# Own keys, values and slot tables inside the first attention instead of in a block ahead of it

## The chip, the cores and the metric

The kernel runs on one Trainium2 chip, on all 8 of its cores, one program on each core with its own share of the data. Each core has a matrix engine (PE, with its weight loads shown as PEld), a vector engine (DVE), a scalar engine (ACT), GpSimd (POOL) and SyncE (SP), which here only issues DMA transfers. The engines run their own instruction lists in order and wait for each other on semaphores. The metric is device microseconds (us) of the slowest core, from one launch to its end.

## The reference

Four layers follow each other on x of 32 batches x 128 rows x 1024, with a context of the same shape:

```
x = x + L0_xattn(layernorm(x), ctx, ctx)   # 8 heads of 64, softmax of q over the head's width, of k over n
x = x + L0_ffn(layernorm(x), ...)          # top 8 of 256 slots; gate from var(x) against the mean over ALL rows
x = x + L1_xattn(layernorm(x), ctx, ctx)   # 32 query heads, 8 key/value heads: k = ctx @ Wk, v = ctx @ Wv
x = x + L1_ffn(layernorm(x), sign, scale)

# in L0_ffn
query = h @ Wq.T;  rq = query @ Wr.T;  rk = aux_keys @ Wr.T
router_scores = rq @ rk.T / sqrt(48) + log_rel
aux_out = (softmax weights) @ aux_values @ Wvd.T @ Wvu.T
norm_var = log1p(var(h)) / mean(log1p(var(h)))
```

The mean over all rows is why every core runs the first attention over all 32 batches, although it owns only 4 of them (OWN = 4) and does the later layers for those 4 alone.

## The kernel before

The program has four blocks, and between two blocks all engines meet at a barrier.

**Opening block** (`own_keys_and_ffn_weights`). It makes the keys and values of the second attention for the core's own 4 batches: SP loads the transposed context and Wk, Wv in 8 slices each, ACT rounds each slice to a high part (lines 236, 238), DVE takes the low part (258, 261), and PE adds three products for each slice and batch (`product`, lines 89 to 91: high x high, low x high, high x low), 96 matmuls of 128x512 into 4 banks `kv_ps`. ACT copies the banks out (244) and SP stores them to `kv_scratch`. Then come the slot tables of the first feed-forward layer: `aux_keys @ Wr.T` and its product with Wr (lines 276, 285), and `aux_values @ Wvd.T` (280, 16 matmuls). The same block's SP queue, through `Opening.load`, also loads what the first attention starts with.

**First attention** (`layer0_attention`), 32 batches i. For one batch: `high_ctx` (ACT, 631) and `low_ctx` (POOL, 465) split the context; `make_k` (PE, 4 tiles t, 6 matmuls each) writes keys into the one `k_bank`; `max_k` (DVE, 727), `exp_k` (ACT, 646) and `turn_k` (DVE, 733) follow, and `make_k` of tile t + 1 waits for `exp_k` of tile t. `shuffle_k` (SP, 433) then issues 16 DMAs of 128 KB that turn the blocks into `k_expT`, and `add_to_c` (PE, 563, 8 steps) needs all of them. On the query side `row_stats` (DVE, 719), `row_scale` (POOL), `make_xn` (ACT, 636 and 638), `low_xn` (POOL), `make_q` (PE, into `q_wide`), `less_max` (DVE, 738 and 741), `exp_q` (ACT, 651), `invert_sum` (DVE, 747), `norm_q` (POOL, 488), `turn_q` (PE, 571), `copy_q` (ACT, 660 and 661), `low_q` (POOL, 496). Both meet in `copy_c` (ACT, 666), `mix_heads` (PE, 582), `scale_mix` (ACT, 676), `low_mix` (POOL), `make_out` in two halves (PE, 12 matmuls each), `take_out` (ACT, 689 and 690), `sum_squares` (PE, 601), `floor_norm` (DVE, 764), `inverse_norm` (POOL, 506), `spread_norms` (PE, 609), `scale_out` (DVE, 769), `add_x` (POOL, 511) and `see_x1` (DVE, 774).

The order of work on each engine is fixed by the table `AT`: every piece has a tick in a batch of 32 ticks, and each engine's list is written by going through the ticks, so that a tick sets only the order within its own engine. Batches overlap: while queries of batch i run, keys of batch i + 1 are made. The names `make_vo` (PE, line 528) and `copy_vo` (ACT, 696) are a small product of two weights needed by the first `mix_heads`.

**Then** `layer0_ffn_layer1_heads` and `layer1_out_and_ffn`, which load `kv_scratch`, the slot tables and x1 back.

Of the kernel before, what the change touches and what calls it, by code (L numbers as in the profile page):

```python
# [137 lines left out]
class Opening:  # L138


    N_WEIGHTS = 6

    def __init__(self, nc, tiles, sems):
        def sb(name, shape, dt=F32):
            return tiles.enter_context(nc.sbuf_tensor(f"a_{name}", shape, dt))

        def sem(name):
            return sems.new(nc.semaphore(f"a_{name}"))

        self.k_blocks = sb("k_blocks0", [P, BLOCKS, T0, QUAD])  # L150
        self.wqT, self.wkT = (self.k_blocks[:, 8 * n:8 * n + HD0 // P].rearrange("p b t i -> p (b t i)") for n in range(2))
        self.bo, self.g = sb("bo", [P, 1]), sb("g", [P, 1])
        self.x, self.ctxT = sb("x0", [P, DM]), sb("ctxT0", [P, KT, P])
        self.ctx_raw, self.ctx_low = [], []
        for r in range(2):
            with nc.sbuf_tensor(f"a_ctx_raw{r}", [P, DM], F32) as raw:
                self.ctx_raw.append(raw)
            self.ctx_low.append(sb(f"ctx_lo{r}", [P, DM], F32R))

        self.k_expT = sb("k_expT1", [P, KT, HD0])  # L160
        self.wv_rows = self.k_expT[:, 0].rearrange("p (t c) -> p t c", c=P)
        self.woT = self.k_expT[:, 1].rearrange("p (t o) -> p t o", o=P)
        self.weights_loaded, self.x_loaded, self.ctxT_loaded = sem("weights_loaded"), sem("x_loaded0"), sem("ctxT_loaded0")
        self.ctx_loaded = [sem(f"ctx_loaded{r}") for r in range(2)]

    def load(self, sp, w):
        sp.dma_start(self.ctx_raw[0][:, :], w["ctx_4096"][0]).then_inc(self.ctx_loaded[0], 16)
        sp.dma_start(self.x[:, :], w["x"][0]).then_inc(self.x_loaded, 16)
        for tile, source in ((self.wkT, w["L0_xattn_WkT"]), (self.wqT, w["L0_xattn_WqT"]),
                             (self.wv_rows, w["L0_xattn_Wv"].rearrange("(t p) c -> p t c", p=P)),  # L170
                             (self.woT, w["L0_xattn_WoT"]), (self.bo[:, :], w["L0_xattn_bo"].rearrange("(p a) -> p a", a=1)),
                             (self.g[:, :], w["L0_xattn_g"].rearrange("a p b -> p (a b)"))):
            sp.dma_start(tile, source).then_inc(self.weights_loaded, 16)
# [1843 lines left out]
```

## Time and profile before

| | |
|---|---|
| median of 3 runs | 1421.62 us (1418.71 to 1608.69) |
| the profiled execution's own time | 1419.56 us |
| its span, slowest core (core 1) | 1417.6 us; the 8 cores from 1405.9 to 1417.6 |
| busy, core 1 | PE 1288.5 us (91%), DVE 1140.3 (80%), POOL 986.3 (70%), ACT 942.5 (66%) |
| DMA | 156.57 MB, mean 110 GB/s |

A span runs from the first to the last instruction of a core. All rows are of core 1, in us from the span's start. "Busy" of PE is modelled, so 100% means that it had no gap, not that it is at its peak; the granted clock is 1.00 at 2.4 GHz and 0.50 at 1.2 GHz. In a row of the timeline a bracket gives the idle time of the engine ahead of the instruction and who ended it.

### The profile page before, as it was taken

The page shows a single profiled execution, that of the slowest core. Times are in us where ns is not written, and L with a number is a line of the kernel's source. Part 1 is how long each engine was busy: PE and PEld are TensorE (multiplying, and loading weights), DVE is VectorE, ACT ScalarE, POOL GpSimd, SP SyncE. Part 2 cuts the span into 40 slices and gives each one's busy share as a digit, 9 for nine tenths or more (in the row PEclk, how much of TensorE's full clock was granted, in tenths as well). Part 3 has the DMA queues.
Part 4 walks back from the last instruction along what each step waited for, and adds up shares of the span by engine and source line. Part 5 has one row for each costly group of instructions (what it writes and reads, how often), then busy time and mean ns, then how long its engine had stood idle before and what let it go on. Part 6 is the DMA issues. An engine that isn't in the chain of part 4 may idle for free. (4 is left out here: it accounts for less than half of the span.)

```text
span 1417.6 us, 19445 instructions; the slowest of 8 cores (1405.9 to 1417.6 us)
## 1 busy us (share of the span) xinstructions
PE 1288.5 (91%) x6442; PEld 962.1 (68%) x6442; DVE 1140.3 (80%) x1581; ACT 942.5 (66%) x1569; POOL 986.3 (70%) x771
## 2 busy tenths in 40 slices
PE   7479999999999999999999999999993688983898
PEld 6257777777777777777777777777762466661686
DVE  3388999999999999999999999999863578984612
ACT  3357877878787887788787878878762446554410
POOL 0148999999999999999999999999893223222200
PEclk9789999999999999999999999999995599996899
DMA  8265554655454455454446545444502300155020
GB/s 259 78 148 120 154 129 120 134 130 123 107 146 105 105 126 129 117 118 135 105 108 131 128 111 134 119 105 101 120 19 82 119 30 16 38 172 193 0 74 30
DMA packets 170055, 156.57 MB, mean 110 GB/s; under 512 B 12130, under 2 KB 150180, under 8 KB 168676
## 3 DMA queue, kind: packets, MB, share of 16 engines
q1 hardware_dynamic: 169956, 155.33, 43.1%
q8 instruction: 52, 0.85, 0.2%
q14 instruction: 47, 0.39, 0.1%
HBM read 78.74 MB, written 9.44 MB: 62 GB/s over the span
## 5 line engine op out<-in xcount | busy, mean ns | idle before, releaser
L496 POOL TENSOR_TENSOR a_q_T_lo<-a_q_T_raw,a_q_T_hi 128x512 fp32r<-128x512 f32 x256 | 328.1, 1282 | 18.1 <-ACT a_q_T_raw L661 18.1
L563 PE MATMUL a_qT_and_c<-a_k_expT,a_ctxT 128*128 128x512 f32 x512 | 265.3, 600 | 0.7 <-DMA a_k_expT<-a_k_blocks 0.7
L488 POOL TENSOR_TENSOR a_q_sm<-a_q_sm,a_q_inv 128x1024 f32<-128x1024 f32 x128 | 243.8, 1905 | 7.2 <-DVE a_q_inv L751 7.1
L660 ACT CAST a_q_T_hi<-a_qT_and_c 128x512 fp32r<-128x512 f32 x256 | 150.4, 587 | 85.2 <-PE a_qT_and_c L571 82.4
L571 PEld LDWEIGHTS a_qT_and_c<-a_ident,a_q_sm 128*128 128x128 f32 x1024 | 125.6, 143 | 69.1 <-issue 61.2
L727 DVE TENSOR_REDUCE a_k_neg<-a_k_bank 128x1 f32<-128x1024 f32 x126 | 152.4, 1209 | 21.2 <-PE a_k_bank L91 21.2
L747 DVE TENSOR_REDUCE a_q_sum<-a_q_sm 128x16 f32<-128x1024 f32 x128 | 153.2, 1197 | 9.8 <-ACT a_q_sm L651 9.8
L741 DVE TENSOR_TENSOR a_q_sm<-a_q_wide,a_q_neg 128x1024 f32<-128x1024 f32 x128 | 156.7, 1225 | 4.5
L571 PE MATMUL a_qT_and_c<-a_ident,a_q_sm 128*128 128x128 f32 x1024 | 155.3, 274 | 3.9 <-ACT a_q_T_raw L661 3.9
L733 DVE STREAM_TRANSPOSE a_k_blocks<-a_k_exp 128x1024 f32<-128x1024 f32 x128 | 156.5, 1224 | 0.6 <-ACT a_k_exp L646 0.3
L646 ACT ACTIVATE a_k_exp<-a_k_bank,a_k_neg 128x1024 f32<-128x1024 f32 x126 | 142.3, 1130 | 16.1 <-DVE a_k_neg L727 16.0
L661 ACT COPY a_q_T_raw<-a_qT_and_c 128x512 f32<-128x512 f32 x256 | 152.9, 597 | 0.0
L738 DVE TENSOR_REDUCE a_q_neg<-a_q_wide 128x16 f32<-128x1024 f32 x128 | 148.7, 1162 | 1.6 <-PE a_q_wide L91 1.6
L89 PE MATMUL a_k_bank<-a_ctx_hi,a_wkT_hi 128*128 128x512 f32 x252 | 130.3, 517 | 16.7 <-ACT a_k_exp L646 11.9
L651 ACT ACTIVATE a_q_sm<-a_q_sm 128x1024 f32<-128x1024 f32 x128 | 137.2, 1072 | 8.8 <-DVE a_q_sm L741 8.8
L89 PE MATMUL a_q_wide<-a_wqT_hi,a_xn_hl_hi 128*128 128x512 f32 x256 | 111.8, 437 | 2.4 <-DVE a_q_sm L741 2.4
L563 PEld LDWEIGHTS a_qT_and_c<-a_k_expT,a_ctxT 128*128 128x128 f32 x512 | 89.1, 190 | 19.8 <-issue 6.9
L91 PE MATMUL a_q_wide<-a_wqT_hi,a_xn_hl_lo 128*128 128x512 f32 x256 | 101.7, 397 | 0.0
L91 PE MATMUL a_o_bank<-a_q_T_hi,a_mix_hl_lo 128*128 128x512 f32 x256 | 101.6, 397 | 0.0
L689 ACT ACTIVATE a_sq<-a_o_bank,a_bo 128x512 f32<-128x512 f32 x64 | 44.2, 690 | 86.0 <-PE a_o_bank L91 86.0
L90 PE MATMUL a_q_wide<-a_wqT_lo,a_xn_hl_hi 128*128 128x512 f32 x256 | 101.3, 396 | 0.0
L90 PE MATMUL a_o_bank<-a_q_T_lo,a_mix_hl_hi 128*128 128x512 f32 x256 | 101.1, 395 | 0.0
(267 smaller groups left out, 2961.2 us busy)
## 6 DMA issues: line engine op xcount, KB each, us to landing
a_k_expT<-a_k_blocks SPq DMA_DIRECT2D x512, 128.0 KB, 2.9
a_ctx_raw<-in_ctx_dram SPq DMA_DIRECT2D x32, 512.0 KB, 6.5
a_x<-in_x_dram SPq DMA_DIRECT2D x32, 512.0 KB, 5.7
a_ctxT<-in_ctx_T_dram SPq DMA_DIRECT2D x32, 512.0 KB, 4.7
b_wq_raw<-in_L_xattn_Wq_dram SPq DMA_DIRECT2D x8, 512.0 KB, 10.9
wo_raw<-in_L_xattn_Wo_dram SPq DMA_DIRECT2D x4, 1024.0 KB, 10.9
sign_raw<-in_L_ffn_sign_dram SPq DMA_DIRECT2D x4, 1024.0 KB, 19.7
kv_ctxT<-in_ctx_T_dram SPq DMA_DIRECT2D x8, 256.0 KB, 5.6
```

Source lines behind the costliest of these rows:

```text
L89: nc.tensor.matmul(out, lhs[0], rhs[0], start=first, stop=False)
L90: nc.tensor.matmul(out, lhs[0], rhs[1], start=False, stop=False)
L91: return nc.tensor.matmul(out, lhs[1], rhs[0], start=False, stop=last)
L488: nc.gpsimd.tensor_tensor(sm, sm, q_inv[n % 2][:, :].unsqueeze(2).to_broadcast([P, 2 * H0, D0]), ALU.mult).then_inc(q_normed, 1)
L496: nc.gpsimd.tensor_tensor(lo, raw, hi.bitcast(F32), ALU.subtract).then_inc(q_low, 1)
L563: nc.tensor.matmul(c_bank[:, :], ctxT[i % 2][:, m], k_expT[i % 2][:, m], start=(m == 0), stop=(m == KT - 1)).then_inc(c_step, 1)
L571: mm = nc.tensor.transpose(qT_bank[:, t * P:(t + 1) * P], q_sm[s // 2 % NPAIR][:, at:at + P], ident[:, :])
L661: nc.scalar.copy(raw, qT_bank[:, :]).then_inc(q_stored, 1)
L727: nc.vector.tensor_reduce(k_neg[:, t:t + 1], key_bank(i, t)[:, :], AX.X, ALU.max, negate=True).then_inc(k_maxed, 1)
L733: nc.vector.transpose(k_blocks[i % 2][:, :, t], k_exp[t % NKE][:, :].rearrange("p (b n) -> p b n", n=QUAD)).then_inc(k_turned, 1)
L741: nc.vector.tensor_tensor(q_sm[n % NPAIR][:, :].rearrange("p (h d) -> p h d", d=D0), qv, q_neg[n % 2][:, :].unsqueeze(2).to_broadcast([P, ...
L747: nc.vector.tensor_reduce(q_sum[n % 2][:, :], q_sm[n % NPAIR][:, :].rearrange("p (h d) -> p h d", d=D0), AX.X, ALU.add).then_inc(q_summed, 1)
```

## The change

The opening block and the class `Opening` are dropped. What they did is now issued inside the first attention.

At its start SP loads only the key weight, the first context, the first x and the query weight, and then goes through the table; `load_vo` (4 DMAs), the split of the query weight, `make_vo`, `copy_vo` and `scale_gain` are pieces of the table at batch 0, and `load_ffn` (the feed-forward weights) at tick 100. In the last batch (LAST = 31) the new pieces `load_own_ctxT` (2 MB, after the last key product), `load_wkv` (2 MB), `load_slots`, `high_wkv`, `high_own_ctxT` (ACT, 8 casts of 128x1024), `low_wkv`, `low_own_ctxT` (DVE, 8), `make_own_kv0` to `3` (PE, 24 matmuls each), `make_routes`, `make_slot_values`, `make_route` (PE), the copies on ACT and `store_own_kv` (SP) are issued; their tiles lie in memory of tiles that the last batch no longer uses (`beneath`), and their banks are `k_bank` and `q_wide`. The block now also ends with a wait for the four stores. Ticks of some old pieces move too.

```diff
 AT = {
+    "store_x1": 77, ..., "load_vo": -54, "load_ffn": 100, "load_own_ctxT": -27, "load_wkv": -20, "load_slots": -6,
+    "make_vo": -40, "make_own_kv0": 32, "make_own_kv1": 37, "make_own_kv2": 54, "make_own_kv3": 62, "make_routes": 69,
+    "make_slot_values": 72, "make_route": 73,
...
+        def issue_once(u, batch, *pieces):
+            for name, piece, *args in pieces:
+                if u == AT[name] + batch * BATCH:
+                    piece(*args)
...
+            def load_wkv():
+                shuffled(sp, LAST - 1)
+                for n, name in enumerate(("L1_xattn_Wk", "L1_xattn_Wv")):
+                    sp.dma_start(wkv_raw[:, :, n * KVD:(n + 1) * KVD],
+                                 w[name].rearrange("(j p) c -> p j c", p=P)).then_inc(own_loaded, 16)
+            def load_own_ctxT():
+                done(sp, k_ready, T0 * LAST + T0 - 1)
+                for b in range(OWN):
+                    sp.dma_start(own_ctxT_raw[:, b], ctxT_in[b]).then_inc(own_loaded, 16)
...
+            def make_own_kv(b):
+                bank = (k_bank if b < 2 else q_wide)[:, (b % 2) * HALF:(b % 2 + 1) * HALF]
...
+                pe.wait_ge(wkv_low, OWN)
+                pe.wait_ge(own_ctxT_low, b + 1)
+                for j in range(KT):
+                    mm = product(nc, bank, [m[:, b, j] for m in own_ctxT], [m[:, j] for m in wkv], j == 0, j == KT - 1)
+                mm.then_inc(own_kv_ready, 1)
...
+            def high_own_ctxT(b):
+                act.wait_ge(own_loaded, 16 * (OWN + 2))
+                shuffled(act, LAST)
+            def copy_own_kv(b):
+                act.wait_ge(own_kv_ready, b + 1)
...
             steps(step)
             for r in range(2):
                 sp.wait_ge(x1_stored[r], 16 * (OWN // 2))
+            sp.wait_ge(own_kv_stored, 16 * OWN)
...
-            own_keys_and_ffn_weights(nc, kv_sems, w, ffn_weights, opening, kv_dram)
-            layer0_attention(nc, attention_sems, w["x"], w["ctx_4096"], w["ctx_T"], opening, keep, x1_dram)
+        layer0_attention(nc, attention_sems, w, ffn_weights, keep, x1_dram, kv_dram)
```

How the order moves, at four places. Line numbers differ between the kernels; the names tell what is what.

SP at the end of the attention, before (L433 is `shuffle_k`, L425 and L420 load the transposed context and x of the last batch):

```order
L433 DMA a_k_expT<-a_k_blocks 32x8x128 x16
L425 DMA a_ctxT<-in_ctx_T_dram 128x1024
L420 DMA a_x<-in_x_dram 128x1024
L433 DMA a_k_expT<-a_k_blocks 32x8x128 x16
L296 UNCONDITIONAL_BRANCH
```

and of the change:

```order
L326 DMA a_k_expT<-a_k_blocks 32x8x128 x16
L318 DMA a_ctxT<-in_ctx_T_dram 128x1024
L313 DMA a_x<-in_x_dram 128x1024
L352 DMA a_own_ctxT_raw<-in_ctx_T_dram 128x1024 x4
L346 DMA a_wkv_raw<-in_L_xattn_Wk_dram 128x8x256
L346 DMA a_wkv_raw<-in_L_xattn_Wv_dram 128x8x256
L326 DMA a_k_expT<-a_k_blocks 32x8x128 x16
L360 DMA a_slot_tables<-in_L_ffn_keysT_dram 64x256
```

Six loads, 4 MB, now stand between the last batch's own loads and its 16 shuffle DMAs.

PE around the last `mix_heads` (L582 before, L556 of the change; L571 and L515 turn queries, L609 and L583 spread norms), before:

```order
L563 MATMUL a_qT_and_c<-a_k_expT,a_ctxT 128x512
L609 MATMUL a_o_bank<-a_ident,a_n_inv 128x128 x4
L571 MATMUL a_qT_and_c<-a_ident,a_q_sm 128x128 x4
L582 MATMUL a_o_bank<-a_vo,a_c_sb 64x128 x8
L609 MATMUL a_o_bank<-a_ident,a_n_inv 128x128 x4
L571 MATMUL a_qT_and_c<-a_ident,a_q_sm 128x128 x8
```

and of the change, from the last product of `make_own_kv0` to the first of `make_own_kv1`:

```order
L91 MATMUL a_k_bank<-a_wkv_hi,a_own_ctxT_lo 128x512
L515 MATMUL a_qT_and_c<-a_ident,a_q_sm 128x128 x4
L556 MATMUL a_o_bank<-a_vo,a_c_sb 64x128 x8
L583 MATMUL a_o_bank<-a_ident,a_n_inv 128x128 x4
L515 MATMUL a_qT_and_c<-a_ident,a_q_sm 128x128 x4
L89 MATMUL a_k_bank<-a_wkv_hi,a_own_ctxT_hi 128x512
```

The first group of 24 own products stands right after the last batch's L583 (spread of batch 30) and ahead of the turn that fed `mix_heads`; the second parts the last two turns.

PE at the block's end, of the change (before, the spread of norms, L609 x8, was PE's last):

```order
L91 MATMUL a_q_wide<-a_wkv_hi,a_own_ctxT_lo 128x512
L583 MATMUL a_o_bank<-a_ident,a_n_inv 128x128 x8
L533 MATMUL a_k_bank<-a_slot_tables,a_wr_and_wrT 48x256
L539 MATMUL a_k_bank<-a_slot_tables,a_slot_valuesT 128x64 x16
L546 MATMUL a_k_bank<-a_slot_tables,a_wr_and_wrT 64x256
L153 UNCONDITIONAL_BRANCH
```

The slot tables' products are now PE's last in the block.

ACT in every batch, after `copy_c` (L666 before, L680 of the change), before:

```order
L666 COPY a_c_sb<-a_qT_and_c 128x512
L651 ACTIVATE a_q_sm<-a_q_sm 128x1024
L660 CAST a_q_T_hi<-a_qT_and_c 128x512
L661 COPY a_q_T_raw<-a_qT_and_c 128x512
L646 ACTIVATE a_k_exp,a_k_sum<-a_k_bank,a_k_neg 128x1024
```

and of the change:

```order
L680 COPY a_c_sb<-a_qT_and_c 128x512
L665 ACTIVATE a_q_sm<-a_q_sm 128x1024
L660 ACTIVATE a_k_exp,a_k_sum<-a_k_bank,a_k_neg 128x1024
L674 CAST a_q_T_hi<-a_qT_and_c 128x512
L675 COPY a_q_T_raw<-a_qT_and_c 128x512
```

The exponential of a key tile has changed places with the copy of turned queries; PE's order within a batch is the same as before but for the new pieces.

## Rows read from the trace of the kernel before

**Rows 1.** Busy time by stage: stretch, length, PE, PEld, DVE, ACT, POOL, PEclk, DMA, GB/s

```profile
10.00:20.00 10.00, 10.00 (x42) 8.17 (x41) 8.07 (x12) 7.01 (x12) 0.00 (x0) 1.00 1.03 285
...
0.00:52.95 52.95, 30.76 (x149) 25.12 (x149) 12.32 (x18) 17.50 (x30) 3.65 (x13) 0.87 0.71 215
52.95:110.38 57.43, 42.37 (x140) 27.72 (x141) 46.39 (x50) 29.50 (x44) 24.67 (x21) 0.85 0.49 110
110.38:1030.60 920.22, 919.43 (x4771) 687.87 (x4770) 857.46 (x1099) 730.37 (x1223) 846.79 (x627) 1.00 0.51 122
1030.60:1056.43 25.83, 24.65 (x132) 17.21 (x131) 17.43 (x24) 16.89 (x32) 23.50 (x17) 1.00 0.03 6
1056.43:1081.73 25.30, 14.64 (x83) 11.59 (x81) 6.14 (x13) 8.04 (x17) 14.23 (x9) 0.77 0.00 0
```

**Rows 2.** Timeline of PE: start, length, what; opening block, then the first attention

```profile
12.57 0.39 PE L89 MATMUL kv_ps<-kv_wkv_hi,kv_ctxT_hl_hi 128*128 128x512 f32 x1
...
31.41 0.39 PE L91 MATMUL kv_ps<-kv_wkv_hi,kv_ctxT_hl_lo 128*128 128x512 f32 x1
...
32.28 3.79 PE L280 MATMUL kv_weights<-kv_wvdT,kv_slot_valuesT 128*128 128x64 f32 x32
...
46.17 2.08 PE L528 MATMUL a_o_bank<-a_k_expT 64*128 64x128 f32 x16 [9.54 <-POOL a_consts L457]
52.95 0.76 PE L89 MATMUL a_k_bank<-a_ctx_hi,a_wkT_hi 128*128 128x512 f32 x1 [4.69 <-POOL a_ctx_lo L465]
```

**Rows 3.** Timeline of ACT, the opening block's third cast and the attention's first

```profile
7.83 0.62 ACT L236 CAST kv_ctxT_hl_hi<-kv_ctxT 128x512 fp32r<-128x512 f32 x1 [0.73 <-DMA kv_ctxT<-in_ctx_T_dram]
...
49.25 1.06 ACT L631 CAST a_ctx_hi<-a_ctx_raw 128x1024 fp32r<-128x1024 f32 x1
```

**Rows 4.** Page, DMA issues: count, KB each, median us from issue to landing

```profile
a_ctx_raw<-in_ctx_dram SPq DMA_DIRECT2D x32, 512.0 KB, 6.5
...
a_ctxT<-in_ctx_T_dram SPq DMA_DIRECT2D x32, 512.0 KB, 4.7
```

**Rows 5.** Timeline of DVE while the attention fills

```profile
89.89 1.29 DVE L719 BATCH_NORM_STATS2 a_ln_stats<-a_x 128x6 f32<-128x512 f32 x2 [0.60 <-DMA a_x<-in_x_dram]
```

**Rows 6.** Timeline of PE in a steady batch: a key product, a turn of queries

```profile
407.62 0.80 PE L89 MATMUL a_k_bank<-a_ctx_hi,a_wkT_hi 128*128 128x512 f32 x1
...
422.58 0.60 PE L571 MATMUL a_qT_and_c<-a_ident,a_q_sm 128*128 128x128 f32 x4
```

**Rows 7.** Timeline of ACT in the same batch

```profile
404.71 1.12 ACT L646 ACTIVATE a_k_exp<-a_k_bank,a_k_neg 128x1024 f32<-128x1024 f32 x1
...
419.90 0.60 ACT L661 COPY a_q_T_raw<-a_qT_and_c 128x512 f32<-128x512 f32 x1
```

**Rows 8.** Timeline of the SP queue in the last batch and after the block

```profile
1004.00 0.33 SPq L425 DMA_DIRECT2D a_ctxT<-in_ctx_T_dram  x1
...
1019.27 10.53 SPq L433 DMA_DIRECT2D a_k_expT<-a_k_blocks  x16
...
1081.73 0.35 SPq L998 DMA_DIRECT2D b_bu<-in_L_ffn_bu_dram  x1
```

**Rows 9.** Timeline of PE from the last batch's first `add_to_c` to the block's end

```profile
1033.84 1.13 PE L563 MATMUL a_qT_and_c<-a_k_expT,a_ctxT 128*128 128x512 f32 x2
...
1056.69 0.63 PE L571 MATMUL a_qT_and_c<-a_ident,a_q_sm 128*128 128x128 f32 x4
1057.66 1.09 PE L582 MATMUL a_o_bank<-a_vo,a_c_sb 128*64 128x128 f32 x16 [0.35 <-DVE a_o L769]
...
1061.71 0.63 PE L571 MATMUL a_qT_and_c<-a_ident,a_q_sm 128*128 128x128 f32 x4 [1.94 <-ACT a_q_T_raw L661]
...
1074.73 1.97 PE L609 MATMUL a_o_bank<-a_ident,a_n_inv 128*128 128x128 f32 x8 [1.99 <-POOL a_n_inv L506]
```

**Rows 10.** Page, costliest groups: the DVE pass over 128x1024

```profile
L741 DVE TENSOR_TENSOR a_q_sm<-a_q_wide,a_q_neg 128x1024 f32<-128x1024 f32 x128 | 156.7, 1225 | 4.5
```

**Rows 11.** The stores of own keys and values: us from issue to landing

```profile
DMA to landing us min/median/max: 2.5/7.9/12.9
```

More of the change, by code:

```diff
@@ L135, in landed @@
         eng.wait_ge(sems[n % len(sems)], 16 * (n // len(sems) + 1))
[L138 to L173, printed above, removed]
-        sp.dma_start(self.ctxT[:, :, :], w["ctx_T"][0]).then_inc(self.ctxT_loaded, 16)
-        sp.dma_start(self.ctx_raw[1][:, :], w["ctx_4096"][1]).then_inc(self.ctx_loaded[1], 16)
@@ L289, in layer0_attention @@
-def layer0_attention(nc, sems, x_in, ctx_in, ctxT_in, opening, keep, x1_dram):
+def layer0_attention(nc, sems, w, ffn, keep, x1_dram, kv_dram):
     with ExitStack() as ctx:
@@ L384, in layer0_attention @@
         block = ctx.enter_context(nc.Block())
-        N_LOADS = opening.N_WEIGHTS
-        def count(piece):
-            return B * BATCH // EVERY.get(piece, BATCH)
+        LAST = B - 1
         def steps(step):
@@ L539, in make_k @@
                     cols = slice(half * HALF, (half + 1) * HALF)
[L540 removed]
+                    mm = product(nc, key_bank(i, t)[:, cols], [m[:, t * P:(t + 1) * P] for m in wkT[0:2]],
                                  [m[:, cols] for m in ctx_hl[i % 2]], True, True)
@@ L572, in turn_q, with make_routes, make_slot_values, make_route @@
                 mm.then_inc(q_turned, 1)
+            def make_own_kv(b):
+                bank = (k_bank if b < 2 else q_wide)[:, (b % 2) * HALF:(b % 2 + 1) * HALF]
+                if b < 2:
+                    done(pe, k_exped, T0 * LAST + T0 - 1)
+                else:
+                    done(pe, q_less, B * KT // 2 - 1)
+                pe.wait_ge(wkv_low, OWN)
[3 more added lines that the diff above has]
+                mm.then_inc(own_kv_ready, 1)
+            def make_routes():
+                pe.wait_ge(tables_loaded, 16 * 9)
+                pe.wait_ge(own_kv_copied, 1)
+                nc.tensor.matmul(k_bank[0:RDIM, 0:SLOTS], wrT, keysT, start=True, stop=True).then_inc(slot_product, 1)
+            def make_slot_values():
+                pe.wait_ge(own_kv_copied, 2)
+                for half in range(SLOTS // P):
+                    for t in range(KT):
+                        mm = nc.tensor.matmul(k_bank[:, HALF + half * BOT:HALF + (half + 1) * BOT],
+                                              slot_valuesT[:, t, half * P:(half + 1) * P], wvdT[:, t],
+                                              start=(t == 0), stop=(t == KT - 1))
+                mm.then_inc(slot_product, 1)
+            def make_route():
+                pe.wait_ge(routes_copied, 1)
+                nc.tensor.matmul(k_bank[0:BOT, 0:SLOTS], wr, slot_routes, start=True, stop=True).then_inc(slot_product, 1)
             def mix_heads(i):
@@ L618, in step @@
                       ("make_q", make_q_pair), ("sum_squares", sum_squares))
+                issue_once(u, 0, ("make_vo", make_vo))
+                issue_once(u, LAST, ("make_own_kv0", make_own_kv, 0), ("make_own_kv1", make_own_kv, 1),
+                           ("make_own_kv2", make_own_kv, 2), ("make_own_kv3", make_own_kv, 3),
+                           ("make_routes", make_routes), ("make_slot_values", make_slot_values),
+                           ("make_route", make_route))
             steps(step)
@@ L682, in take_out @@
                 done(act, out_made, 2 * i + half)
+                if i == 0 and half == 0:
+                    act.wait_ge(vo_loaded, 16 * 4)
                 if half == 0:
@@ L767, in scale_out @@
                 o = o_sb[i % 2][:, half * HALF:(half + 1) * HALF]
+                if i == 0 and half == 0:
+                    dve.wait_ge(s_gain, 1)
                 done(dve, n_spread, 2 * i + half)
```

300 lines of the change are left out of this document (157 added, 143 removed), and 9 rows, old and new, of the table AT.

## The prediction

> **What bounds the kernel now.** I read the page first, then the busy time by stage, then the timelines of PE, ACT and DVE at both ends of the first attention. The stage table [rows 1] is to show four things. From 110.38 to 1030.60 us, 30 batches from one copy of the context to the next, PE has 919.4 of 920.2 us busy at full clock: 30.7 us a batch, bound by PE alone. The opening takes 52.95 us before the attention's first key product, and its PE is busy for 30.8 of them with work that nothing in the attention waits for. The fill, to 110.38, has 15 us of PE idle, and the end of the block, from 1056.43 to 1081.73, has PE busy for 14.6 of 25.3 us at a mean clock of 0.77. So own work done in the opening is all on the path, and at the block's end it would meet an engine with some 10 us idle and some slow. The later blocks are not touched: block two starts with SP's first load at 1081.73 [rows 8], and I carry everything behind it over unchanged.
>
> **Opening, removed.** The attention's first key product starts at 52.95 [rows 2], 3.70 us after ACT begins to cast the first context at 49.25 [rows 3], the cast and POOL's low part. Of the change, the same chain starts when the first context has landed. It is the second DMA that SP issues, so 768 KB are in by then. In the opening block ACT's third cast, at 7.83, waited for the fourth DMA, when 256+128+128+256 = 768 KB were in [rows 3]. Its packets were smaller; in steady batches a 512 KB load at the head of its group lands 4.7 us after issue and the third of a group after 6.5 [rows 4], which with an issue near 1.2 us gives 5.9 and 7.7. I take 7.5: first key product at 11.2, **-41.8 us** (-43.4 with 5.9, -41.4 with 7.8). The query weight, the next context and the four DMAs of `load_vo` come 0.5 to 9 us later and are used 7 us or more behind that product.
>
> **Fill, +1.5 us.** `make_vo` (2.08 us of PE [rows 2]) moves between two key products, where the chain key, maximum, exponential, key is serial; by the waits there I keep 1 us of it. DVE now does `row_stats` ahead of a key maximum: in batch 1 that first waits for x, to 89.89, then takes 1.3 us [rows 5], so that the maximum which had run ahead of it comes 3 us later; PE's following waits absorb two thirds. The two overlap partly. Bounds: -1 (the reordering brings the queries forward) and +4 (both in full, 2.1 + 3.2 less what PE idles).
>
> **Steady batches, 0.** PE's order is unchanged, and PE has no gap, so only a new wait of PE counts. Two moved pieces come near one. The copy of turned queries on ACT ended at 420.50 [rows 7] and now has an exponential of 1.1 us ahead of it: 421.6, while PE's next turn, which waits for it, starts at 422.58 [rows 6]. The exponential at 404.71 [rows 7] now stands behind a copy of 0.93 us and ends at 406.8; PE's next key product starts at 407.62 [rows 6]. Both keep 0.8 us or more. `see_x1`, `row_stats`, `low_ctx` and `add_x` shift DVE and POOL by 1.2 to 2.4 us inside margins of 2.6 us and more.
>
> **Shuffle of the last batch, +0.3 us.** Behind the loads at 1004.00 SP now issues 4 MB, and only then the 16 shuffle DMAs, which still wait for DVE until 1019.27 [rows 8]. 5.2 MB must pass. At the 285 GB/s of the opening block's small packets, from 10 to 20 us [rows 1], they would be through 18 us after 1005, at 1023; a context row is a packet of 4 KB and should come faster, so I take 1020.5. The shuffles were issued over 10.5 us, to 1029.8; some 2.6 us later the last has landed, near 1032.4, and PE's first `add_to_c` is at 1033.84 [rows 9]. A backlog of 1.3 us fits in 1.4. Bounds: 0, and +2.5 with 1023. By the Trainium skill, "DMA: Bandwidth & Descriptors", section on queues, rings and completion order, each DMA engine consumes the descriptors of one issuer's ring in order, so that the shuffles cannot overtake the loads; a rule against this change. The same page gives an HBM limit of some 358 GB/s for a core, by which the loads would take 14.6 us, an estimate from that page, and the wait would be nil.
>
> **Casts and low parts in the last batch, 0.** 8 casts of 1.06 us on ACT (the form at 49.25 [rows 3]) and 8 DVE passes of about 1.2 us (the nearest form [rows 10]) are 8.5 and 9.8 us, into 25.83 us in which ACT has 16.9 and DVE 17.4 busy [rows 1]. They fit: ACT 25.4, DVE 27.2 with the next stage's first microseconds to spare. Following the two orders by hand, the low part that `make_own_kv0` needs is ready near 1055.6, and PE gets there at 1056.69. If that cover is gone, each us is a us of PE.
>
> **Block's end.** PE now goes on where the row at 1056.69 stands [rows 9]. A 128x512 product of this kind takes (31.41 - 12.57) / 83 = 0.227 us [rows 2], so one `make_own_kv` takes 5.45. The small pieces are taken by the distance between starts, 0.1 to 0.2 us under their busy time. In order: own0 5.45; turn 0.44; `mix_heads` 1.03; spread 0.48; turn 0.50; own1 5.45; turn 0.44; two halves of `make_out` 24 x 0.23 = 5.50; own2 5.45, which covers `take_out`; `sum_squares` 1.84; own3 5.45, which covers `floor_norm` and POOL's inverse (PE idled 1.99 there [rows 9]); spread 1.1; routes 0.6; slot values 3.7 [rows 2]; route 0.6. That is 38.0 us: PE ends at 1094.7, with no gap, so at full clock. Beside it `scale_out`, `add_x` and `see_x1` of the last batch need no more than the 7.0 us from the spread's start at 1074.73 to block two [rows 8, 9]; the spread now starts at 1088.7, so they end by 1095.7, not last. Last is now the store of the fourth own tile: `copy_own_kv3` stands behind `scale_route` on ACT, which waits for PE's last product: 0.4 + 0.6 + semaphores 0.1, to 1095.8; issue 0.35, landing 2.5 to 2.9 with an idle queue ([rows 11], the least); the barrier 0.4. Block two starts at 1099.2 instead of 1081.73: **+17.5 us**. Bounds: +14 if the store and ACT's tail are quicker and the products before the spread overlap more, and +27.5 to +31 if nothing is covered (96 x 0.227 + 3.7 + 1.7 = 27.2, and the store's 3.5).
>
> **The sum.** -41.8 + 1.5 + 0 + 0.3 + 17.5 = -22.5 us. The profiled execution took 1419.56 us with a span of 1417.6; so 1395.1 and, with the 1.96 around it, **1397 us**. That execution lies 2.06 below the median of 1421.62, so against the median the gain reads as 24.6 us, 1.7%; about 2% (28.4 us, 1393.2) is what a measurement of this kernel can tell from no change.
>
> **Rivals.**
> *The end costs its full price (0.17).* PE's added 27 us are not covered because the low parts come late or because the clock drops. For it: before, the clock fell to a mean of 0.77 in just that stretch [rows 1], after waits of 0.35 and 1.94 us at 1057.66 and 1061.71 [rows 9]. Against: both waits lie behind own products now. At +28 the time is 1407.5; if half of the 120 large products ran at 1.2 GHz, 60 x 0.23 = 14 us more, 1411. By the Trainium skill, "TensorE: Matmul & The Clock Gate", what is actually happening, the throttled state is the default and activity releases it, so a gapless end should keep its clock.
> *Everything falls well (0.16).* First context at 5.9, fill -1, end +14: -30.1, 1389 us. This is the case of faster by over 2%; it needs 4 of those 7.6 us.
> *Steady batches get a wait (0.08).* The two margins of 0.8 and 1.0 us are gone, say because ACT starts the pair later than in the batch I read. Each 0.1 us of PE wait costs 3.1 us over 31 batches: 0.25 gives 1405; from 0.73 us a batch on, the change is slower than before, and from 1.7 on by over 2%.
> *The shuffles wait in the ring (0.05).* If the 5.2 MB pass at 138 GB/s or less, as a queue shared by 8 cores might, the last batch's context steps come 23 us late and the change brings nothing; at the 215 GB/s that the opening's stage averaged [rows 1], they end at 1029.4, some 9 us late less 1.4, and the time is 1405.
> *Own work is done but the opening isn't shorter (0.02):* the first products wait for something else, as the load of `load_vo`. 1415 to 1439 us, the second being 1397 + 42.
> *As worked out (0.52),* with 1392 to 1402 as its own range.
>
> **How the numbers follow.** The likeliest gives 1397. The range 1389 to 1408 takes the quick case and the full price of the end, and leaves out the 1411, most of the shuffle case beyond 9 us and the slow cases, together under 0.2. Faster by over 2% is the quick case and the lower edge of the likeliest: 0.20. Slower by over 2% needs over 53 us against this sum: 0.02. Within 2%: 0.78.
>
> **What would show it.** In the changed kernel's trace: the first key product at 10.5 to 11.5 us; a first copy of the context (110.38 before) near 70, and 30 batches in 920 us between copies, with PE at full clock; the last batch's first `add_to_c` without a wait on `a_k_expT`; `make_own_kv0` not waiting for DVE; PE without gap from there to the last slot product, 38 us, at clock 1.00; block two 1081.73 - 22.5 = 1059 us after the start; and the last wait of the block on the store. It is wrong if PE waits in steady batches, or if the gap-free end isn't one.

## The result, and the profile after

The changed kernel takes **1401.55 us** (median of 4, 1400.52 to 1404.51), the kernel before beside it 1421.62 (median of 3, 1418.71 to 1423.38). In some executions of any kernel here the cores of one die, or some of them, show a lower granted clock and take longer; times, ratios and cores given below are of the others. The ratio is 0.9865, with a 95% interval of 0.9837 to 0.9892: 1.35% less time, an interval clear of 1, but less than the 2% at which a change counts here as faster. The forecast was 1397 us and a range of 1389 to 1408. Against the median the gain is 20.1 us, where 24.6 were forecast. The span of the slowest core went from 1417.6 (core 1) to 1399.7 us (core 4), by 17.9 us where 22.5 were forecast.

Busy time by stage of the changed kernel, core 4, with the columns of [rows 1]: opening to the first key product, fill to the first copy of the context, 30 batches, the last batch, and from its copy to block two.

```profile
0.00:11.00 11.00, 0.00 (x0) 0.00 (x0) 0.69 (x1) 3.56 (x4) 3.33 (x12) 1.00 0.75 202
11.00:68.56 57.56, 42.68 (x156) 28.41 (x157) 46.25 (x51) 30.43 (x46) 24.98 (x22) 0.91 0.59 125
68.56:990.40 921.84, 921.05 (x4771) 687.84 (x4770) 871.98 (x1099) 732.58 (x1222) 846.57 (x627) 1.00 0.57 127
990.40:1022.70 32.30, 27.36 (x132) 18.92 (x131) 22.59 (x28) 24.21 (x39) 24.54 (x16) 0.89 0.30 77
1022.70:1064.63 41.93, 38.51 (x215) 31.59 (x213) 11.07 (x18) 11.21 (x25) 17.74 (x10) 0.97 0.07 26
```

Beside [rows 1] the stages read: 52.95 became 11.0; the fill 57.43 became 57.56 (57.52 from 11.04); the 30 batches 920.22 became 921.84; the last batch 25.83 became **32.30**; the end 25.30 became 41.93; and from block two on 335.87 (1417.6 - 1081.73) became 335.07 (1399.7 - 1064.63). The fourth stage is 6.5 us longer, where the forecast had 0.3: most of what is missing from the gain went there.

PE and ACT of the opening, the same core, by start and length (the rows that answer to [rows 2, 3]):

```profile
11.04 0.77 PE L89 MATMUL a_k_bank<-a_ctx_hi,a_wkT_hi 128*128 128x512 f32 x1 [11.04 <-POOL a_ctx_lo L404]
```

```profile
7.36 1.04 ACT L645 CAST a_ctx_hi<-a_ctx_raw 128x1024 fp32r<-128x1024 f32 x1 [2.44 <-DMA a_ctx_raw<-in_ctx_dram]
```

The first key product starts at 11.04 us, 3.68 after the cast that waited for the first context's load.

SP's queue in the last batches (start and length of the issues), then the landings of the own loads (KB each, median us from issue to landing), then PE (answering to [rows 8, 4, 9]):

```profile
963.81 0.33 SPq L318 DMA_DIRECT2D a_ctxT<-in_ctx_T_dram  x1
964.18 0.43 SPq L313 DMA_DIRECT2D a_x<-in_x_dram  x1
964.66 2.59 SPq L352 DMA_DIRECT2D a_own_ctxT_raw<-in_ctx_T_dram  x4
967.29 0.59 SPq L346 DMA_DIRECT2D a_wkv_raw<-in_L_xattn_Wk_dram  x1
967.92 6.53 SPq L346 DMA_DIRECT2D a_wkv_raw<-in_L_xattn_Wv_dram  x1
979.52 14.05 SPq L326 DMA_DIRECT2D a_k_expT<-a_k_blocks  x16
```

```profile
a_own_ctxT_raw<-in_ctx_T_dram SPq DMA_DIRECT2D x4, 512.0 KB, 10.3
a_wkv_raw<-in_L_xattn_Wk_dram SPq DMA_DIRECT2D x1, 1024.0 KB, 15.7
a_wkv_raw<-in_L_xattn_Wv_dram SPq DMA_DIRECT2D x1, 1024.0 KB, 19.4
```

```profile
997.86 2.04 PE L507 MATMUL a_qT_and_c<-a_k_expT,a_ctxT 128*128 128x512 f32 x2 [4.15 <-issue]
```

The second weight load lands at 967.92 + 19.4 = 987.3 us, 8 us into the shuffles. Issuing the 16 shuffles takes 14.05 us instead of 10.53. The last of them is issued at 993.0 and lands 4.8 us later (before, at 1029.2 and 2.6 us later):

```profile
L326 SPq DMA_DIRECT2D a_k_expT<-a_k_blocks x1: 615/615/615, 993.0 to 993.0; - x1
DMA to landing us min/median/max: 4.8/4.8/4.8
```

PE stands for 4.15 us ahead of the last batch's first `add_to_c`; its first products after that run at half clock (2.04 us for two that take 1.02 to 1.13 otherwise, [rows 9]). The profile puts the wait down to "issue"; the last shuffle lands at 997.8 us, just ahead of the 997.86 at which PE goes on.

ACT and SP at the end of the block:

```profile
1056.95 0.36 ACT L632 COPY a_slot_tables<-a_k_bank 48x256 f32<-48x256 f32 x1 [12.28 <-PE a_k_bank L533]
1057.22 0.58 ACT L624 COPY a_own_kv<-a_q_wide 128x512 f32<-128x512 f32 x1
...
1061.24 0.38 ACT L636 ACTIVATE ffn_route<-a_k_bank 64x256 f32<-64x256 f32 x1 [0.31 <-PE a_k_bank L546]
1061.52 0.57 ACT L624 COPY a_own_kv<-a_q_wide 128x512 f32<-128x512 f32 x1
```

```profile
1041.61 20.83 SPq L364 DMA_DIRECT2D kv_scratch<-a_own_kv  x4
1064.63 0.34 SPq L1043 DMA_DIRECT2D b_bu<-in_L_ffn_bu_dram  x1
```

The last thing in the block is, as forecast, `copy_own_kv3` behind `scale_route`, its store (issued until 1062.44) and the barrier. What the forecast did not look at stands above it: `copy_own_kv2`, whose product gave way to PE's next instruction at 1047.99, waits until 1057.22 behind `copy_routes`.

### The profile page after: what moved, and what is told of

Read it like the earlier page. It is cut to its first block and busy times, and to the rows that moved or that the text cites. A ratio compares the mean times of both kernels' runs of the same rounds, so it can differ in the third digit from the quotient of the medians.

```text
span 1399.7 us, 19396 instructions; the slowest of 8 cores (1388.8 to 1399.7 us)
## 1 busy us (share of the span) xinstructions
PE 1284.0 (92%) x6442; PEld 957.8 (68%) x6442; DVE 1153.0 (82%) x1573; ACT 942.0 (67%) x1561; POOL 990.5 (71%) x771
## 5 line engine op out<-in xcount | busy, mean ns | idle before, releaser
L515 PEld LDWEIGHTS a_qT_and_c<-a_ident,a_q_sm 128*128 128x128 f32 x1024 | 125.6, 143 | 67.4 <-issue 59.0
L515 PE MATMUL a_qT_and_c<-a_ident,a_q_sm 128*128 128x128 f32 x1024 | 155.4, 274 | 2.0 <-ACT a_q_T_raw L675 2.0
L507 PEld LDWEIGHTS a_qT_and_c<-a_k_expT,a_ctxT 128*128 128x128 f32 x512 | 89.8, 191 | 24.3 <-issue 11.1
L91 PE MATMUL a_k_bank<-a_ctx_hi,a_wkT_lo 128*128 128x512 f32 x252 | 101.2, 402 | 0.0
L90 PE MATMUL a_k_bank<-a_ctx_lo,a_wkT_hi 128*128 128x512 f32 x252 | 100.6, 399 | 0.0
## 6 DMA issues: line engine op xcount, KB each, us to landing
wo_raw<-in_L_xattn_Wo_dram SPq DMA_DIRECT2D x4, 1024.0 KB, 11.2
```

The costliest lines, as they stand in the source:

```text
L90: nc.tensor.matmul(out, lhs[0], rhs[1], start=False, stop=False)
L91: return nc.tensor.matmul(out, lhs[1], rhs[0], start=False, stop=last)
L507: nc.tensor.matmul(c_bank[:, :], ctxT[i % 2][:, m], k_expT[i % 2][:, m], start=(m == 0), stop=(m == KT - 1)).then_inc(c_step, 1)
L515: mm = nc.tensor.transpose(qT_bank[:, t * P:(t + 1) * P], q_sm[s // 2 % NPAIR][:, at:at + P], ident[:, :])
```

## The cores, stage by stage

The last batch differs by core, so one core's rows are no measure of it. This table, in us, is worked out from the timelines of all eight cores of the profiled executions: means over the cores, least and most in brackets.

| kernel (profiled executions) | last batch | its copy to block two | block two to the end | span, mean / slowest |
|---|---|---|---|---|
| before (1) | 25.8 (25.8 to 25.8) | 24.3 (23.7 to 25.7) | 331.5 | 1410.7 / 1417.6 |
| changed (3) | 29.4 (27.15 to 32.5) | 41.95 | 332.3 | 1393.9 / 1399.7 to 1400.9 |
| behind (1) | 28.4 (27.9 to 30.2) | 48.9 | 332.8 | 1399.8 / 1405.1 |
| other_ring (1) | 32.7 (30.7 to 33.8) | 41.9 | 333.4 | 1397.9 / 1403.2 |
| kv_first (2) | 28.9 (27.15 to 32.2) | 39.15 | 333.5 | 1391.3 / 1395.4, 1396.9 |
| ctx_behind (1) | 27.2 (27.1 to 27.5) | 42.0 | 335.2 | 1394.4 / 1399.3 |
| both of these (2) | 27.2 (27.1 to 28.3) | 39.2 | 334.3 | 1390.6 / 1394.8, 1395.8 |
| half (1) | 29.1 (27.2 to 32.0) | 31.6 | 332.7 | 1383.7 / 1389.6 |
| no_own (1) | 26.0 (25.8 to 26.4) | 31.4 | 335.3 | 1382.6 / 1388.2 |

The 30 batches ahead of it take 921.8 to 922.0 us on every core of each (920.2 before).

The runs were made in three groups, on chips numbered 4, 7 and 4 again, and the kernel before took another time in each (medians 1424.3, 1433.9 and 1420.8 us), so only edits of one group are compared with one another. Medians in us: in the first group the changed kernel (run again) 1401.99, behind 1406.83, other_ring 1403.8, kv_first 1397.29; in the second ctx_behind 1399.67, ctx_behind_kv_first 1397.28, half 1392.32, no_own 1388.09; in the third the changed kernel 1402.19, kv_first 1401.04, both 1397.10, both with the old due times 1397.7.

## Experiment 1: what keeps the last shuffles

The changed kernel once more, as the yardstick (again).

> The changed kernel once more, beside the edits of it. Its profiled execution so far had 30 batches of 30.9 us on every core, and then a last batch, between the last two copies of the context, of 27.2 to 32.3 us by core (25.8 before on each). Both theories of that spread expect it again with other cores on the slow end: 0.984 to 0.989 of before, last batch 27 to 33 us.

It came as expected on the spread (27.16 to 31.54 us, on other cores than before), with a median of 1401.99 us. Core 3 had a wait of 0.1 us, core 6 one of 3.6 us. The wait isn't tied to a core.

**behind**: the weights' loads behind the shuffles, counted on a semaphore apart, and the casts and low parts of two of the own contexts ahead of theirs (the entries of the table that change).

```diff
-    "load_wkv": -20,
-    "high_wkv0": -1, "high_wkv1": 5, "high_wkv2": 8, "high_wkv3": 11,
-    "high_own_ctxT0": 17, "high_own_ctxT1": 17, "high_own_ctxT2": 22, "high_own_ctxT3": 26,
-    "low_wkv0": -1, "low_wkv1": -1, "low_wkv2": 6, "low_wkv3": 16,
-    "low_own_ctxT0": 16, "low_own_ctxT1": 22, "low_own_ctxT2": 29, "low_own_ctxT3": 31,
+    "load_wkv": -14,
+    "high_wkv0": 11, "high_wkv1": 17, "high_wkv2": 18, "high_wkv3": 22,
+    "high_own_ctxT0": 5, "high_own_ctxT1": 8, "high_own_ctxT2": 26, "high_own_ctxT3": 27,
+    "low_wkv0": 16, "low_wkv1": 22, "low_wkv2": 23, "low_wkv3": 29,
+    "low_own_ctxT0": 6, "low_own_ctxT1": 9, "low_own_ctxT2": 31, "low_own_ctxT3": 32,
```

> Two of the four MB of own loads (the weights) go behind the last batch's 16 shuffles on SP, and the casts of the own contexts ahead of those of the weights. Theory A, the last shuffles queue behind the own loads' packets: with 2 MB instead of 4 ahead of them, and those issued 15 us earlier than the first shuffle, their landing goes back to what it was before, PE's wait ahead of the first add_to_c (4.15 us on the slowest core) is gone on every core, the last batch takes 26 to 27.5 us on all eight, the span falls by 4 to 6 us: 0.982 to 0.984 of before. Theory B, the shuffles are late for something that the loads don't cause (other cores' traffic, DVE's turns): the last batch keeps 27 to 32 us and the time stays at 0.9865. Rival C, the weights now land too late: own0 waits for their low parts at 1034, and the time is equal or worse although the wait is gone.

PE, core 4 of that run:

```profile
1016.29 0.65 PE L583 MATMUL a_o_bank<-a_ident,a_n_inv 128*128 128x128 f32 x4
1022.36 0.77 PE L89 MATMUL a_k_bank<-a_wkv_hi,a_own_ctxT_hi 128*128 128x512 f32 x1 [5.42 <-issue]
1022.92 0.63 PE L90 MATMUL a_k_bank<-a_wkv_lo,a_own_ctxT_hi 128*128 128x512 f32 x1
```

Theory A and rival C together. The wait ahead of the first `add_to_c` fell to 0 to 0.48 us on all eight cores, so it is the loads that make it. The last batch still took 27.9 to 30.2 us, more than the 26 to 27.5 expected: in the new order of the casts PE waited for the copy of turned queries (1.4 us at once on core 4, 0.4 otherwise). And the weights' low parts, which DVE made until 1022.3, now held `make_own_kv0` for 5.42 us and left PE at half clock (0.63 us for a product of 0.40): the end went from 41.95 to 48.9 us, and the kernel is 4.8 us slower than the changed one. A wait was moved, not removed.

**other_ring**: the same loads, issued by ACT, with the same due times and waits.

```diff
-                    sp.dma_start(own_ctxT_raw[:, b], ctxT_in[b]).then_inc(own_loaded, 16)
+                    act.dma_start(own_ctxT_raw[:, b], ctxT_in[b]).then_inc(own_loaded, 16)
...
-                    sp.dma_start(wkv_raw[:, :, n * KVD:(n + 1) * KVD],
+                    act.dma_start(wkv_raw[:, :, n * KVD:(n + 1) * KVD],
```

> The same 4 MB at the same places in the order, but issued by ACT's queue instead of SP's. Theory A1, order within SP's own queue: shuffles no longer stand behind the loads, PE's wait ahead of the last batch's first add_to_c goes to under 1 us, last batch 26 to 28 us on all cores, time 4 us less than the changed kernel's, less up to 1 us for six issues on ACT. Theory A2, the shared DMA engines and memory bandwidth: the bytes are the same and overlap the shuffles as before, so the wait stays at 1 to 5 us and the time as it is.

Core 3 of that run: the issues of ACT's queue, SP's, and PE.

```profile
967.96 0.88 ACTq L604 DMA_DIRECT2D a_own_ctxT_raw<-in_ctx_T_dram  x2
...
974.39 0.60 ACTq L598 DMA_DIRECT2D a_wkv_raw<-in_L_xattn_Wv_dram  x1
```

```profile
978.44 16.21 SPq L326 DMA_DIRECT2D a_k_expT<-a_k_blocks  x16
```

```profile
998.73 2.04 PE L496 MATMUL a_qT_and_c<-a_k_expT,a_ctxT 128*128 128x512 f32 x2 [6.18 <-issue]
```

A1 is refuted. On a queue of their own the shuffles are issued no faster (11.7 to 16.2 us) and PE waits 3.8 to 6.2 us. One thing differs besides the queue: ACT comes to its issues 3 to 7 us later than SP did, so more was outstanding when the shuffles began; that may account for the longer wait, but not for there being one. What the shuffles share with the loads is the DMA engines and the way to memory. The Trainium skill, "DMA: Bandwidth & Descriptors", queues, rings and completion order, says that a DMA engine takes packets from its rings in turn; a second ring then buys no more than a share of the same engine. The waits of 3.8 to 6.2 us agree with that.

**ctx_behind**: the own contexts' loads behind the shuffles, the weights ahead as they were and counted on a semaphore apart (`wk_loaded`), so that their casts don't wait for the contexts.

```diff
-    "load_own_ctxT": -27
+    "load_own_ctxT": -14
...
```

> Mirror of the run behind: the two MB of own contexts go behind the last shuffles, the weights keep their place and their early casts. The contexts' casts stand late in ACT's order anyway (from 1012 us). Theory A (bytes in flight delay the shuffles): as in behind, PE's wait ahead of the last batch's first add_to_c is 0 to 0.5 us on every core (1 to 4.7 in the changed kernel), the last batch 27.2 to 28.1 us, and, since own0's low parts come as early as in the changed kernel, block two follows 42 us behind the last copy: 2 to 5 us less than the changed kernel on the cores that waited. Theory B (it is the half that was issued last ahead of the shuffles, here the weights, that is in their way): waits of 1 to 3 us stay.

Theory A in the main. The last batch took 27.14 to 27.17 us on seven cores (27.53 on core 5, whose wait of 1.65 us is above the 0.5 expected) and block two followed 42.0 us behind the copy: in this order the late half is one whose casts come late anyway. The weights then land like this (core 0 of the run pair2, which has the same loads; 15.7 and 19.4 us above):

```profile
a_wkv_raw<-in_L_xattn_Wk_dram SPq DMA_DIRECT2D x1, 1024.0 KB, 9.7
a_wkv_raw<-in_L_xattn_Wv_dram SPq DMA_DIRECT2D x1, 1024.0 KB, 12.3
```

So 2 MB pass ahead of the shuffles nearly without a wait, 4 MB do not. But the mean span of this run is no shorter (1394.4 against 1393.9): the stretch behind block two took 335.2 us in the mean of the cores.

## Experiment 2: what the end of the block costs

**half** leaves out 4 of the 8 contraction tiles of each own tile.

```diff
-                for j in range(KT):
+                for j in range(4):
...
```

> Leaves out half of the own key and value products (4 of the 8 contraction tiles: 48 of 96 products of 128x512), everything else as in the changed kernel, so own_kv is wrong by that. Theory P, PE sets the end gapless: the distance from the last copy of the context to block two (41.92 us) falls by the full 48 x 0.227 = 10.9 us, to 31.0. Theory Q, own products are by half under waits of the end's own chain (mixing, taking out, norms: PE idled 10 us in that stage before): the first half is nearly free, the fall is 6 to 9 us, and PE shows the waits of before again behind make_out and sum_squares.

31.6 us from the copy to block two, 10.3 less than 41.95 for 48 products (10.9 by the row's rate): theory P, nearly in full. PE still has no wait there but one of 0.6 to 0.7 us.

**no_own** leaves out the other half too, but for one stand-in product for each tile, and the own loads, casts and low parts.

> Leaves out the own work almost whole: no own loads, no casts, no low parts, one product in place of 24 for each own tile; copies, stores, the slot tables and their products stay. It prices the moved own work in its new place, all in one. By the working of the prediction: no wait ahead of the first add_to_c and a last batch of 25.83 us as before (if the casts and low parts cost the last batch 1.3 us, as its least value of 27.16 in the changed kernel suggests), block two 42 - 92 x 0.227 x (0.65 to 1) = 21 to 28 us behind the last copy, 25 as before being the likeliest with the slot products inside, and 1378 to 1384 us. If the last batch stays at 27.2, its extra 1.3 us have another cause than the casts.

The end did not shorten further: 31.4 us, where I expected 21 to 28. PE, core 5 of that run:

```profile
1021.29 0.63 PE L515 MATMUL a_qT_and_c<-a_ident,a_q_sm 128*128 128x128 f32 x4 [1.69 <-ACT a_q_T_raw L672]
...
1028.83 1.95 PE L572 MATMUL a_o_bank<-a_ones,a_sq 128*128 128x1 f32 x16 [1.12 <-ACT a_o L703]
...
1032.76 1.97 PE L580 MATMUL a_o_bank<-a_ident,a_n_inv 128*128 128x128 f32 x8 [1.65 <-POOL a_n_inv L445]
1034.66 1.09 PE L530 MATMUL a_k_bank<-a_slot_tables,a_wr_and_wrT 64*48 64x256 f32 x2
1035.67 7.09 PE L536 MATMUL a_k_bank<-a_slot_tables,a_slot_valuesT 128*128 128x64 f32 x32
```

and its busy time by stretch (columns as above):

```profile
1028.00:1034.00 6.00, 3.52 (x23) 3.21 (x24) 0.54 (x5) 1.54 (x4) 1.65 (x1) 0.85 0.14 49
1034.00:1040.00 6.00, 6.00 (x27) 4.88 (x25) 2.89 (x6) 0.84 (x2) 2.35 (x1) 0.50 0.12 44
```

Without own products PE waits again as in [rows 9] (1.69, 1.12, 1.65 us), the granted clock falls from 1.00 to 0.50, its lower level, and the slot values take 7.09 us instead of 3.79. So of the 92 products that no_own leaves out 44 are free: they fill waits and keep the clock. The 48 that half leaves out cost nearly their full price. Half of the own products in the same place is as quick as none. What no_own has at the end beyond the kernel before (31.4 against 24.3 us) is the slot tables at the lower clock, four single products, and the copies and stores.

The last batch fell to 26.0 us in the mean, so nearly all of the 1.3 us by which the least of it had grown (27.15 against 25.83) comes from the own casts, low parts or loads. PE's waits narrow it down. PE's waits in the last batch of core 3 of the run again, a core without a wait for shuffles, then DVE and POOL there:

```profile
PE a_qT_and_c L515 <- ACT a_q_T_raw L675: 1.2, 3, 0.4
PE a_q_wide L89 <- DVE a_q_sm L780: 1.0, 1, 1.0
```

```profile
995.73 4.75 DVE L746 TENSOR_TENSOR a_wkv_lo<-a_wkv_raw,a_wkv_hi 128x1024 fp32r<-128x1024 f32 x2
```

```profile
997.11 4.51 POOL L435 TENSOR_TENSOR a_q_T_lo<-a_q_T_raw,a_q_T_hi 128x512 fp32r<-128x512 f32 x2
```

```profile
L746 DVE TENSOR_TENSOR a_wkv_lo<-a_wkv_raw,a_wkv_hi x4: 1210/1866/2509, 995.7 to 1012.6; 128x1024 fp32r<-128x1024 f32 x4
```

The first wait is there before the change too, and in no_own; the second is new, 1.0 us for `less_max`, which stands on DVE behind two low parts. Those took 4.75 us, 2.4 each, where the fastest of the four took 1.21; POOL's two beside them took 4.51 us instead of the usual 2 x 1.28. Laid end to end, two of 1.21 and two of 1.28 are 5.0 us, so the durations are those of instructions that took turns. By the Trainium skill, "SBUF — State Buffer", who interferes with whom, a DVE instruction with both inputs in SBUF contends with a GpSimd instruction that reads SBUF; the durations agree. That it is this alone which makes the 1.3 us is inferred from the wait, not tried.

The same wait shows what a late shuffle costs. These are PE's waits in the last batch of two more cores, each with a last batch of 27.15 us: core 2 of the changed kernel, which waits for the shuffles, and core 0 of ctx_behind, which does not.

```profile
PE a_qT_and_c L507 <- issue: 1.0, 1, 1.0
PE a_q_wide L89 <- DVE a_q_sm L780: 1.1, 1, 1.1
```

On every core with a last batch of 27.13 to 27.17 us, in whatever run, the two waits add up to 0.9 to 1.1 us. So the first 1.0 us of a wait for the shuffles costs nothing: PE would have waited that long for `less_max` a little later. A longer wait also costs clock. In the first execution of the changed kernel core 3 waited 3.0 us, kept a granted clock of 1.00 and took 28.9 us; core 4 waited 4.15 us, had a mean of 0.89 and took 32.3 us: 1.15 us more of waiting, 3.4 us more of time.

**kv_first**: the copies of own tiles 2 and 3 on ACT ahead of `copy_routes`.

```diff
-    "copy_own_kv2": 62, "copy_own_kv3": 83, "copy_routes": 60, "store_own_kv2": 57, "store_own_kv3": 82
+    "copy_own_kv2": 60, "copy_own_kv3": 61, "copy_routes": 62, "store_own_kv2": 56, "store_own_kv3": 58
```

> On ACT the copies of the third and fourth own tile go ahead of copy_routes, and their stores on SP accordingly. If the block ends on the fourth tile's store (copy behind scale_route, issue, landing, then the barrier), the store is out some 5 us earlier, the block ends with scale_route, and block two starts about 2.5 us sooner after the last copy of the context: 39.5 instead of 41.97 us. If the end is the x1 chain or PE's last product alone, nothing moves: 41.9. By time this is 0.18%, at the edge of what the rounds tell; the distance from copy to block two is read from the trace.

ACT, core 5 of the run kv_first2:

```profile
1051.30 0.59 ACT L624 COPY a_own_kv<-a_q_wide 128x512 f32<-128x512 f32 x1 [6.75 <-PE a_q_wide L91]
...
1057.02 0.38 ACT L636 ACTIVATE ffn_route<-a_k_bank 64x256 f32<-64x256 f32 x1 [0.31 <-PE a_k_bank L546]
1057.66 2.33 ACT L1312 CAST b_uq_high<-ffn_uq_raw 128x2560 fp32r<-128x2560 f32 x1 [0.27 <-PEq L153]
```

39.1 to 39.2 us on every core: the store was the end, worth 2.8 us, and now `scale_route` is, with block two's first cast 0.6 us behind its start.

## Experiment 3: a better version, and the steady batches

> ctx_behind and kv_first together. kv_first alone gave 39.15 us from the last copy of the context to block two (41.92 in the changed kernel), on every core. If the two savings lie in different stretches they add: last batch 27.2 to 28.1, then 39.2, and 1393 to 1395 us, 0.7 to 1% under the changed kernel. If the wait removed was partly hidden by the slower end, less than 3 us under kv_first.

The two savings lie in different stretches, and in their stretches they add: last batch 27.3, then 39.2 us. By time it is 1397.28, 2.4 under ctx_behind, and less than I expected.

The comparison within one group of runs:

> The changed kernel again, as the yardstick of the three edits on this chip: about 1402 us, last batch 27 to 32 us by core, block two 41.9 us behind the last copy of the context.

> kv_first again on the same chip as the changed kernel. It was 5.1 us under it by time where its trace shows 2.8 us at the end of the block. If only the 2.8 us are real: 1399 us. If the whole 5 us come again: 1397.

> Both edits, on the same chip as the changed kernel and kv_first. The traces so far gave a last batch 1 to 3 us shorter in the mean, and then a later stage (block two to the end) that took 334 to 335 us in the mean of the cores instead of 331.6 to 333.6. If the cores' wait in the last batch is simply removed: 1394 to 1395 us, 2 to 3 under kv_first. If it is given back when all cores start block two's loads nearly together (within 3.5 us instead of 5.5 to 6): 1397, equal to kv_first.

The changed kernel 1402.19 (ratio to before 0.9868, 0.9854 to 0.9883); kv_first 1401.04 (0.9859, 0.9845 to 0.9874); both **1397.10** (0.9834, 0.9821 to 0.9848). Both together beat the changed kernel by 5.1 us, with intervals that don't overlap. kv_first was 4.7 us under the changed kernel in the first group and 1.2 here, while its traces show the same 2.8 us on both: the slowest core's time moves by some 2 us with who waits, and the mean of the cores says it better (1391.3 against 1393.9).

The mean of the cores also shows where the rest of the gain went. From kv_first to both, the last batch loses 1.6 us, the stretch behind block two gains 0.8, and the mean span falls by 0.6. The slowest core profits from the narrower spread: block two starts within 2.4 us on the eight cores of pair2 and within 5.1 in kv_first2. In four of the runs with block two's starts within 3.6 us of each other, that stretch took 334.1 to 335.3 us in the mean, and 331.5 to 333.6 in those with 5 us or more. Shared loads at its start would do that; but behind and other_ring also start within 3.7 us and took 332.8 and 333.4, so this stays a tendency and no cause shown.

> Both edits and, for the pieces that the kernel before had already, its due times instead of the changed ones. The period of the steady batches was 30.845 us in the kernel before and is 30.90 in the changed one. If the due times make the difference, the 30 batches go from 921.83 back to 920.2 us, and the time is 1.6 us under pair2. If it is something else (where the buffers lie), the 30 batches stay at 921.8.

```diff
-    "exp_k1": -46, "exp_k3": -32, "take_out0": 44, "scale_mix": 35, "norm_q": 6, "low_ctx": -68, "max_k2": -48,
+    "exp_k1": -47, "exp_k3": -31, "take_out0": 45, "scale_mix": 37, "norm_q": 4, "low_ctx": -66, "max_k2": -46,
...
```

(The entries stand together here; ten more due times likewise.) The 30 batches took 921.8 to 921.9 us on the six cores read. The due times are not what costs 1.6 us. The time was 1397.7, not below pair2. The trace says where the 1.6 us are, though not why: PE has no wait in these batches in either kernel, and from start to start the same 160 instructions a batch take 0.055 us longer in sum, by up to 2 ns a product (232.7 ns instead of 230.5 for one of `make_k`, `ctx_hi` x `wkT_lo`, but 231.6 instead of 232.8 for one of `make_out`, `q_T_hi` x `mix_hl_lo`). It is the same in best. What is left is what the edit didn't touch, the places of the buffers among it; that was not tried.

## Why the prediction held, and where its steps missed

The time lies in the forecast's range, and 4.6 us above the forecast. By its own terms, for the cores that were slowest, core 1 before and core 4 after:

- **Opening, -41.8 forecast, -41.9 measured.** First key product at 11.04 against 11.2, after a cast at 7.36 against 7.5. Right in value and in its chain.
- **Fill, +1.5; measured +0.1** between these two cores (57.43 to 57.52 us from the first key product to the first copy). But the fill differs by some 2 us between the cores of each kernel, and in the mean over all cores, and over the three executions of the changed kernel, it grew by 1.4 us (56.45 to 57.87), as forecast.
- **Steady batches, 0; measured +1.6.** PE still has no wait: the period went from 30.85 to 30.90 us. I had read "no new wait" as "no change"; why PE's pace changed stays open. The two margins that I feared held.
- **Shuffle of the last batch, +0.3; measured +5.2 on the slowest core, +2.3 in the mean** (32.3 and 29.4 against the least of 27.15). This is the step that missed most. "5.2 MB must pass [...] so I take 1020.5" set a rate of some 330 GB/s; the last load landed 23.5 us after the first issue (963.81 to 987.3), 5.2 MB in that time are 221 GB/s (the shuffles' own bytes passed in the last 8 us of it), and even the bound of 285 was too fast. The reason given for the higher rate, packets of 4 KB, did not carry: the 3 MB in such rows had landed at 978.1 us, 14.3 us after the first issue, which is 220 GB/s too; the weights behind them come in rows of 1 KB, which the forecast did not count apart. The slack was larger than the 1.4 us that I took: before, the last shuffle landed at 1031.8 us, 2.0 ahead of PE. And the clock after the wait was not in the term. The rival that spoke of 215 GB/s had the rate nearly right and got a chance of 0.05. Its reason, that shuffles cannot overtake within a ring, is not needed for the wait, as other_ring shows; its price of 7.6 us was above the 5.4 that any core lost with the loads on SP's queue.
- **Casts and low parts, 0; measured +1.3.** "8 DVE passes of about 1.2 us (the nearest form)": that form has one operand in PSUM. With both in SBUF beside POOL's work, a pass took up to 2.5 us, and `less_max` behind two of them held PE for 1.0 us (hidden on cores that waited for the shuffles). The sum of busy times said they fit; the order on DVE decided. `make_own_kv0` found its low part ready, as forecast.
- **Block's end, +17.5; measured +16.6** (25.30 to 41.93), and 17.6 in the mean of the cores, as forecast. PE ran 38.5 us from the copy to its last product (38.3 forecast), without a wait and at a mean clock of 0.97, so the rival "the end costs its full price" fell. The end on the store was right, and was 1.1 us shorter than I took it. half and no_own show why the sum held: 44 products are hidden and 48 are not.
- **Behind block two, 0; measured -0.8** for these two cores, +0.8 in the mean.

Sum on the slowest cores: -41.9 + 0.1 + 1.6 + 6.5 + 16.6 - 0.8 = -17.9. The last batch is 6.2 us over its terms and the steady batches 1.6; opening, fill, end and block two gave 3.2 back, which leaves the 4.6 between forecast and measurement.

Most of these 3.2 us are the choice of two cores. In the mean over all cores the terms are -41.9 + 1.4 + 1.65 + 3.6 + 17.65 + 0.8 = -16.8 us: opening, fill and end are within 0.2 us of their terms, and the forecast of -22.5 is off by 5.7, of which 3.3 lie in the last batch, 1.65 in the steady batches and 0.8 behind block two. That the slowest core came nearer to the forecast than this is luck.

## What to carry to other kernels

Before bulk loads are put in a tail, count what is in flight when the next small transfer on the critical path is due, and price it at the rate that the trace shows with all cores loading at once. Of two bulk loads, put behind the small transfer the one whose first user is last; here that removed the wait but took only 0.6 us off the mean span, since a later stage grew. In this block, work put where PE waits was free up to the length of the waits and also kept the clock up; beyond that it cost its whole price, so half of it was as quick as none. When a short copy frees a store, its place on the copying engine can matter as much as the engine's time: here 2.8 us for five entries in a table.

## What the runs showed that I had not expected

- A second queue did not shelter the shuffles: with the loads on ACT's queue PE waited 3.8 to 6.2 us (0 to 4.7 on SP's).
- SP itself was held while it issued: 6.53 us for one load of 1 MB with 3 MB of own loads ahead of it, 0.69 with 1 MB ahead (pair2).
- DVE's subtractions with both operands in SBUF and POOL's took turns: 4.75 and 4.51 us for pairs that take 2.4 and 2.6 alone.
- Leaving out all own products was no quicker at the end than leaving out half (31.4 and 31.6 us): PE waited again, and the clock fell to its lower level behind the waits.
- A wait for the shuffles of up to 1.0 us cost nothing, since PE then waited that much less for `less_max`.
